# Pairwise bilinear products: x split into two parts in place of four, two fields per transpose, and a ring of thirteen tiles of x

## What was changed

x is split into one high and one low part per field (64 columns in place of 128), so a matmul against the identity transposes two neighbouring fields at once: 13 transposes per tile in place of 25. In the transposed tile one field of a pair lies in the upper 64 partitions and the other in the lower 64; ScalarE copies each half twice, to both halves of x_stack. The split of a tile goes in three pieces in place of four. The parts of x take half the SBUF, and the packed parts of W are kept elsewhere; in what is freed, the ring of x has thirteen tiles in place of nine, all loaded before the first store is issued. Tile 0 is stored in the nine pieces that tiles 1 and 2 had before (in place of seventeen), tile 1 in five, and all others in three.

```diff
-    SLOTS, T_BANKS, RING = 3, 2, 9
-
-    AHEAD, AFTER = 4, {7: (4, 5), 12: (6,), 16: (7, 8)}
+    SLOTS, T_BANKS, RING = 3, 2, 13
...
-    TURNS = [(8, 10, 7, 11), (9, 6, 12, 5), (13, 4, 14, 3), (15, 2, 16, 1), (17, 0, 18, 19), (20, 21, 22, 23), (24,)]
-    NT = len(TURNS)
...
-    PIECES = [(7, 12), (0, 7), (12, 19), (19, F - 1)]
+    TURNS = [(8, 10, 6, 12), (4, 14, 2, 16), (0, 18, 20, 22), (24,)]
+    HALVES = [(0, 0), (0, 1), (1, 1), (1, 0), (2, 1), (2, 0), (3, 0)]
...
+    PIECES = [(6, 14), (0, 6), (14, F - 1)]
...
-    THIRD = [(2, 7, 12), (5, 4, 7), (5, 12, 15), (9, 0, 4), (10, 15, F - 1)]
-    SECOND = [(2, 7, 12), (4, 5, 7), (4, 12, 14), (5, 4, 5), (5, 14, 15), (7, 2, 4), (9, 0, 2), (9, 15, 17), (10, 17, F - 1)]
-    FIRST = [(0, 8, 9), (0, 10, 11), (1, 7, 8), (1, 11, 12), (2, 9, 10), (3, 6, 7), (3, 12, 13), (5, 4, 5), (5, 14, 15),
-             (4, 5, 6), (4, 13, 14), (7, 2, 4), (7, 15, 17), (9, 0, 1), (10, 18, F - 1), (8, 1, 2), (8, 17, 18)]
+    SECOND = [(2, 7, 12), (5, 4, 7), (5, 12, 15), (9, 0, 4), (10, 15, F - 1)]
+    FIRST = [(2, 7, 12), (4, 5, 7), (4, 12, 14), (5, 4, 5), (5, 14, 15), (7, 2, 4), (9, 0, 2), (9, 15, 17), (10, 17, F - 1)]
...
-    USUAL_TURNS = [3, 2, 2, 2, 2, 2, 2, 2, 2, 3, 3]
+    USUAL_TURNS = [2, 2, 0, 0, 1, 2, 1, 1, 1, 2, 1]
...
-        return FIRST if t == 0 else SECOND if t in (1, 2) else THIRD if t == 3 else STORES
+        return FIRST if t == 0 else SECOND if t == 1 else STORES
...
-        x_parts = [sb(f"x_parts{h}", [P, F - 1, PARTS, D], fp32r) for h in range(2)]
+        x_parts = [sb(f"x_parts{h}", [P, F - 1, 2, D], fp32r) for h in range(2)]
...
-            src = x_sb[t % RING][:, lo:hi, :].unsqueeze(2).to_broadcast([P, hi - lo, 2, D])
-            return src, x_parts[t % 2][:, lo:hi, 0::2, :], x_parts[t % 2][:, lo:hi, 1::2, :]
+            return x_sb[t % RING][:, lo:hi, :], x_parts[t % 2][:, lo:hi, 0, :], x_parts[t % 2][:, lo:hi, 1, :]
...
             load_pack(sp, 1)
             load_x(sp, 1)
             load_pack(sp, 2)
             load_w(sp, 5)
-            for t in range(2, AHEAD):
+            for t in range(2, RING):
                 load_x(sp, t)
             for t in range(TILES):
-                for n, (u, lo, hi) in enumerate(stores_of(t)):
-                    if t == 0:
-                        for k in AFTER.get(n, ()):
-                            load_x(sp, k)
+                for u, lo, hi in stores_of(t):
...
-            def x_empty(t, c):
+            def stack(t, h):
...
+                c, odd = HALVES[h]
+                n = len(TURNS[c])
+                at = place[TURNS[c][0]]
+                half = P // 2
+                src = turned[(t * NT + c) % T_BANKS][odd * half:(odd + 1) * half, 0:n * P]
                 act.wait_ge(x_turned, t * NT + c + 1)
-                nc.scalar.activation(x_stack[:, at:at + n], turned[(t * NT + c) % T_BANKS][:, 0:n],
-                                     ACT.Copy).then_inc(x_stacked, 1)
+                for k in range(2):
+                    done = nc.scalar.activation(
+                        x_stack[k * half:(k + 1) * half, :].rearrange("p (f r) -> p f r", r=P)[:, at + odd:min(at + 2 * n, F - 1):2, :],
+                        src.rearrange("p (f r) -> p f r", r=P), ACT.Copy)
+                done.then_inc(x_stacked, 1)
...
             for t in range(1, TILES):
+                x_high(t + 1, 0)
                 x_high(t + 1, 1)
+                stack(t, 4)
+                copy(t, 1)
+                stack(t, 5)
                 x_high(t + 1, 2)
-                x_empty(t, 4)
-                copy(t, 1)
-                x_empty(t, 5)
-                x_empty(t, 6)
-                x_high(t + 1, 3)
-                x_empty(t + 1, 0)
+                stack(t, 6)
                 copy(t, 5)
-                x_empty(t + 1, 1)
-                x_high(t + 2, 0)
+                stack(t + 1, 0)
+                stack(t + 1, 1)
                 copy(t, 8)
-                x_empty(t + 1, 2)
-                x_empty(t + 1, 3)
+                stack(t + 1, 2)
+                stack(t + 1, 3)
...
-                done = nc.tensor.matmul(turned[j % T_BANKS][:, at:at + P], x_parts[t % 2][:, i, :, :].rearrange("p r d -> p (r d)"),
-                                        ident_r[:, :], start=True, stop=True)
+                done = nc.tensor.matmul(turned[j % T_BANKS][0:n, at:at + P], x_parts[t % 2][:, i:i + n // (2 * D), :, :]
+                                        .rearrange("p f r d -> p (f r d)"), ident_r[:, :], start=True, stop=True)
```

More of the change, by code:

```diff
@@ L70, in pairwise_bilinear_kernel @@
             ("unit", 4), ("unit", 5), ("parts", 8), ("unit", 6), ("parts", 9), ("unit", 7), ("unit", 8), ("unit", 9), ("unit", 10)]
-    TURNS = [(8, 10, 7, 11), (9, 6, 12, 5), (13, 4, 14, 3), (15, 2, 16, 1), (17, 0, 18, 19), (20, 21, 22, 23), (24,)]
-    NT = len(TURNS)
-    place = {i: n for n, i in enumerate(i for fields in TURNS for i in fields)}
-    turn_of = {i: c for c, fields in enumerate(TURNS) for i in fields}
-    PIECES = [(7, 12), (0, 7), (12, 19), (19, F - 1)]
+    TURNS = [(8, 10, 6, 12), (4, 14, 2, 16), (0, 18, 20, 22), (24,)]
+    HALVES = [(0, 0), (0, 1), (1, 1), (1, 0), (2, 1), (2, 0), (3, 0)]
+    NT, NH = len(TURNS), len(HALVES)
+    PAIR_AT = [i for pairs in TURNS for i in pairs]
+    place = {i + k: 2 * n + k for n, i in enumerate(PAIR_AT) for k in range(2)}
+    turn_of = {i + k: c for c, pairs in enumerate(TURNS) for i in pairs for k in range(2)}
+    stack_of = {i: HALVES.index((turn_of[i], i % 2)) for i in range(F - 1)}
+    PIECES = [(6, 14), (0, 6), (14, F - 1)]
     NP = len(PIECES)
@@ L90, in pairwise_bilinear_kernel @@
     HIGH, LOW = 0, 1
-    PACK_AT = [(1, 20, 0), (1, 12, 16), (0, 5, 9)]
     STORES = [(5, 4, 15), (9, 0, 4), (10, 15, F - 1)]
-    THIRD = [(2, 7, 12), (5, 4, 7), (5, 12, 15), (9, 0, 4), (10, 15, F - 1)]
-    SECOND = [(2, 7, 12), (4, 5, 7), (4, 12, 14), (5, 4, 5), (5, 14, 15), (7, 2, 4), (9, 0, 2), (9, 15, 17), (10, 17, F - 1)]
-    FIRST = [(0, 8, 9), (0, 10, 11), (1, 7, 8), (1, 11, 12), (2, 9, 10), (3, 6, 7), (3, 12, 13), (5, 4, 5), (5, 14, 15),
-             (4, 5, 6), (4, 13, 14), (7, 2, 4), (7, 15, 17), (9, 0, 1), (10, 18, F - 1), (8, 1, 2), (8, 17, 18)]
+    SECOND = [(2, 7, 12), (5, 4, 7), (5, 12, 15), (9, 0, 4), (10, 15, F - 1)]
+    FIRST = [(2, 7, 12), (4, 5, 7), (4, 12, 14), (5, 4, 5), (5, 14, 15), (7, 2, 4), (9, 0, 2), (9, 15, 17), (10, 17, F - 1)]
     CHUNKS = [(4, 15), (0, 4), (15, F - 1)]
     chunk_of = {i: c for c, (lo, hi) in enumerate(CHUNKS) for i in range(lo, hi)}
-    USUAL_TURNS = [3, 2, 2, 2, 2, 2, 2, 2, 2, 3, 3]
+    USUAL_TURNS = [2, 2, 0, 0, 1, 2, 1, 1, 1, 2, 1]
     WARM_UP = 16
     def stores_of(t):
-        return FIRST if t == 0 else SECOND if t in (1, 2) else THIRD if t == 3 else STORES
+        return FIRST if t == 0 else SECOND if t == 1 else STORES
     def chunk_stores(t, c):
@@ L146, in pairwise_bilinear_kernel @@
         b_sb = sb("b_sb", [B_ROWS, B_COLS], fp32)
-        b_rest = sb("b_rest", [B_ROWS, B_COLS], fp32)
         b_parts = sb("b_parts", [B_ROWS, 3, B_COLS], bf16)
@@ L197, in pack @@
         def pack(part, j):
-            half, at = PACK_AT[j][0], PACK_AT[j][1 + part]
-            return x_parts[half][:, at:at + BANK // P, :, :].rearrange("p f r d -> p (f r d)")
+            if j == PACKS - 1 and part == LOW:
+                return x_parts[1][:, PIECES[-1][0]:PIECES[-1][0] + BANK // (2 * D), :, :].rearrange("p f r d -> p (f r d)")
+            at = unit_at[SPREAD[-1] - 1 + j] + part * BANK
+            return W_stack[:, at:at + BANK]
         def load_pack(eng, j):
@@ L225, in _ @@
             load_w(sp, 5)
-            for t in range(2, AHEAD):
+            for t in range(2, RING):
                 load_x(sp, t)
             for t in range(TILES):
-                for n, (u, lo, hi) in enumerate(stores_of(t)):
-                    if t == 0:
-                        for k in AFTER.get(n, ()):
-                            load_x(sp, k)
+                for u, lo, hi in stores_of(t):
                     a, z = first_col(lo), first_col(hi)
-                    if t > 0 or not by_gps(t, u):
-                        sp.wait_ge(vec_done, vec_units(t, u))
-                    if t > 0 or by_gps(t, u):
+                    sp.wait_ge(vec_done, vec_units(t, u))
+                    if gps_units(t, u):
                         sp.wait_ge(gps_done, gps_units(t, u))
@@ L292, in _ @@
             x_low(1, 2)
-            x_low(1, 3)
             multiply(0, 8)
-            x_low(2, 0)
             pool.wait_ge(w_low_done, NW)
@@ L300, in _ @@
                 pool.wait_ge(x_in[t % RING], 16 * (t // RING + 1))
+                x_low(t + 1, 0)
+                multiply(t, 1)
                 x_low(t + 1, 1)
                 x_low(t + 1, 2)
-                multiply(t, 1)
-                x_low(t + 1, 3)
                 multiply(t, 5)
-                x_low(t + 2, 0)
                 multiply(t, 8)
@@ L338, in x_high @@
```

(127 more changed lines are left out.)

## The computation

```python
v_i = x[:, i_idx, :]
v_j = x[:, j_idx, :]
t = jnp.einsum('bpd,ped->bpe', v_i, W) + b[None, :, :]
return t * v_j          # (2048, 325, 32) in float32, 85.2 MB
```

## Baseline

| what | value |
|---|---|
| time, median of 3 runs | 245.43 us (245.39 to 246.28) |
| the profiled execution: time / span in the trace | 246.18 us / 244.4 us |
| busy: TensorE, VectorE, ScalarE, GpSimd | 211.1, 164.6, 145.4, 183.6 us |
| moved by DMA | 95.34 MB, mean 390 GB/s; 85.20 MB of it written |
| chain that ended last | PE 43%, DMA 32%, POOL 6% |

### Profiler output for the unedited kernel

How to read it: one execution, slowest core, us unless ns; L and a number is a source line. 1 busy time by engine, 2 the same in 40 slices (tenths; PEclk the granted TensorE clock), 3 DMA queues, 4 the chain that set the end, 5 groups by cost and what they waited for, 6 DMA issues and landing times.

```text
span 244.4 us, 3945 instructions
## 1 busy us (share of the span) xinstructions
PE 211.1 (86%) x1317; PEld 171.4 (70%) x1342; DVE 164.6 (67%) x328; ACT 145.4 (60%) x239; POOL 183.6 (75%) x164
## 2 busy tenths in 40 slices
PE   7898999999999999999699998989898989993000
PEld 2576888888888888878578786868687878762000
DVE  5885877878787878777557777767676867685000
ACT  4698876666667676766537675757567574621000
POOL 7012999999999999998939898897979797565000
PEclk9999999999999999999979999999999999999555
DMA  6998899999999999999999999999999999999940
GB/s 230 348 331 268 322 378 372 405 426 408 409 425 428 429 422 446 405 423 425 426 423 433 431 419 441 406 444 405 438 416 441 410 440 410 440 407 427 425 204 21
DMA packets 15048, 95.34 MB, mean 390 GB/s; under 512 B 2101, under 2 KB 3125, under 8 KB 11445
## 3 DMA queue, kind: packets, MB, share of 16 engines
q1 hardware_dynamic: 14757, 94.79, 94.5%
q10 hardware_dynamic: 272, 0.31, 0.4%
HBM read 9.82 MB, written 85.20 MB: 389 GB/s over the span
## 4 chain that ended last, share of the span: by engine, by line
PE 43%; DMA 32%; POOL 6%; issue 3%; DVE 3%; ACT 3%; POOLq 1%; SPq 1%; DVEq 0%
DMA out_dram<-out_sb 29%; PE slot L534 19%; PE slot L526 15%; PE turned L518 7%; POOL out_sb L282 6%; ACT t_sb L354 2%; DVE out_sb L443 2%; DMA b_sb<-in_L_rec_b_dram 2%; PE slot L564 2%; DMA bias_rows<-b_parts 1%; POOLq L127 1%; SPq L221 1%; DVE W_stack L428 1%; ACT W_stack L326 0%; ACT W_stack L317 0%
## 5 line engine op out<-in xcount | busy, mean ns | idle before, releaser
L443 DVE TENSOR_TENSOR out_sb<-slot,x_sb 128x544 f32<-128x544 f32 (+18 forms) x306 | 151.3, 553 | 56.0 <-PE slot L534 41.6
L534 PE MATMUL slot<-W_stack,x_stack 128*128 128x512 f32 (+15 forms) x560 | 141.7, 364 | 0.0
L282 POOL TENSOR_TENSOR out_sb<-t_sb,x_sb 128x768 f32<-128x768 f32 (+3 forms) x94 | 119.3, 1290 | 27.1 <-ACT t_sb L354 26.4
L526 PE MATMUL slot<-bias_rows,ones 128*128 128x512 bf16 (+1 forms) x311 | 105.0, 385 | 9.1 <-DVE out_sb L443 7.9
L534 PEld LDWEIGHTS slot<-W_stack,x_stack 128*128 128x128 f32 x560 | 98.2, 193 | 12.2
L518 PE MATMUL turned<-ident_r,x_parts 128*128 128x128 f32 x400 | 101.5, 324 | 0.7 <-DVE x_parts L423 0.7
L346 ACT ACTIVATE x_stack<-turned 128x512 fp32r<-128x512 f32 (+1 forms) x112 | 60.7, 551 | 44.6 <-PE turned L518 44.4
L518 PEld LDWEIGHTS turned<-ident_r,x_parts 128*128 128x128 f32 x400 | 76.0, 196 | 2.4 <-issue 1.1
L272 POOL TENSOR_TENSOR x_parts<-x_sb,x_parts 128x448 fp32r<-128x448 f32 (+2 forms) x60 | 62.0, 1048 | 12.1 <-ACT x_parts L338 11.9
L354 ACT ACTIVATE t_sb<-slot 128x1024 f32<-128x1024 f32 x47 | 48.3, 1027 | 25.0 <-PE slot L534 23.3
L526 PEld LDWEIGHTS slot<-bias_rows,ones 128*128 128x128 bf16 x336 | 31.2, 97 | 30.0 <-DVE out_sb L443 10.4
(11 more groups left out here) (19 smaller groups left out, 10.7 us busy)
## 6 DMA issues: line engine op xcount, KB each, us to landing
out_dram<-out_sb SPq DMA_DIRECT2D x12, 2816.0 KB, 17.5
out_dram<-out_sb SPq DMA_DIRECT2D x13, 1504.0 KB, 17.9
out_dram<-out_sb SPq DMA_DIRECT2D x13, 880.0 KB, 19.7
x_sb<-in_r_x_dram SPq DMA_DIRECT2D x16, 416.0 KB, 6.2
out_dram<-out_sb SPq DMA_DIRECT2D x3, 1280.0 KB, 9.0
out_dram<-out_sb SPq DMA_DIRECT2D x3, 720.0 KB, 7.4
out_dram<-out_sb SPq DMA_DIRECT2D x3, 576.0 KB, 10.3
out_dram<-out_sb SPq DMA_DIRECT2D x2, 784.0 KB, 8.9
```

The lines of the kernel that those rows point to most:

```text
L282: last = nc.gpsimd.tensor_tensor(out_sb[t % 2][:, a:a + w], t_sb[n % 2][:, at:at + w], x_sb[t % RING][:, i + 1:F, :].rearrange("p f d -> p ...
L443: last = nc.vector.tensor_tensor(out_sb[t % 2][:, a:a + w], slot[use_of(t, u) % SLOTS][:, at:at + w], x_sb[t % RING][:, i + 1:F, :].rearra ...
L526: nc.tensor.matmul(slot[use_of(t, u) % SLOTS][:, lo:hi], ones[:, n // 3, :], bias_rows[:, at:at + hi - lo], start=True, stop=False)
L534: done = nc.tensor.matmul(slot[use_of(t, u) % SLOTS][:, a:z], x_stack[:, place[i] * P:(place[i] + 1) * P], W_stack[:, unit_at[u] + a:unit_ ...
```

## Measured

New time over old: 1.0071, so slower.

The changed kernel takes 247.52 us (median of 7 runs, 247.01 to 249.09) against 245.86 us before (median of 7 as well, 245.39 to 246.28): a ratio of 1.0071, 95% interval 1.0054 to 1.0088. It is slower by 0.7%, where 2% faster was forecast. The profiled execution took 247.88 us, its span is 245.8 us.

The account below looks back on a forecast made before the run. The DMA queue was taken to bound the kernel from about 36 us on. Early loads worth 4.9 us, perhaps another microsecond from coarser stores, which a late first store may take back, led to 240.5 us, range 238 to 243.5.

Parts of the forecast that it names:

- the price of ScalarE: ScalarE, each tile: seven copies of 0.55 us become twelve of that size and two small ones, while the split halves.
- ScalarE's work per tile: ScalarE, each tile: 6.9 + 1.0 + 3.0 = 11 us, below 12.4 us of stores, so the queue should stay ahead.
- the DMA queue, not an engine, bounds the kernel before: From about 36 us on: the DMA queue is the bound, moving 428 GB/s between 72 and 90 us.
- the loads of x would fill the queue early: From 12 to 30 us: thirteen tiles of x fill the queue, bringing the missing 2.1 MB, worth 4.9 us.
- Units 0 to 2: Tile 0: these units are ready for one large store at about 25 us, until when the loads should last.
- coarser stores of tiles 1 to 3: Stores of tiles 1 to 3: larger pieces may give another microsecond.
- The way to slower: Tile pace: ScalarE, waiting on TensorE, takes about 13.8 us, the queue runs dry, about 249 us; chance of slower 0.08.

## Afterwards

### Why the prediction was wrong

The main cause: the changed kernel copies every transposed field twice, in halves of 64 partitions, and ScalarE takes as long for a half as for a whole (591 against 596 ns). Its copies cost 121.8 us in place of 60.7 us. They make 3.1 of the 6.7 us by which tile 0 ends late (38.7 us in place of 32.0), and a tile then takes 12.61 us, where 11.2 us were measured without the second copies. From 24 to 72 us the DMA queue runs short of stores: it moves 348 GB/s in place of 392, which loses 5.0 us where the early loads had won 2.3 us. With the second copies left out and all else as changed, the kernel took 242.57 us, and the queue moved 411 GB/s in that stretch; with them it takes 247.52 us.

The step that failed is the price of ScalarE. The prediction set 11 us of ScalarE's work per tile against 12.4 us of stores, concluded that the queue stays ahead, and put nothing on tile 0. Step by step:

- That the DMA queue, not an engine, bounds the kernel before, was right: its share is 1.00 from 24 to 72 us and 1.01 from 72 to 210 us, and the kernel before with all nine tiles of x loaded ahead and the coarser stores gained 1.2 us with no engine faster.
- That the loads of x would fill the queue early was right up to 24 us: 379 GB/s in place of 298 from 12 to 24 us. The term was mis-sized. From 12 to 30 us it was to bring 2.1 MB, or 4.9 us; measured are 6 us x (348 + 411 + 326) GB/s = 6.5 MB in place of 5.6, that is 0.9 MB or 2.2 us. Of the missing 1.2 MB, 0.5 MB are from 12 to 18 us, where the queue moved 348 and not 428 GB/s at a share of 0.99, and 0.6 MB from 24 to 30 us, where it ran dry and its share is 0.79.
- For tile 0 the prediction gave ScalarE no cost; it counted the extra copies for later tiles only. This failed first: in tile 0 ScalarE also prepares W, and the extra copies come on top. Units 0 to 2 were ready in time, as their large store went out at 23.1 us where about 25 us was forecast, but the next store followed only at 29.4 us, and from 29 to 30 us the queue moved nothing. Without the second copies in tile 0 alone, tile 0 ended at 35.6 us in place of 38.7 and the kernel took 244.11 us. That is 3.1 of the 6.7 us by which tile 0 ends late. In the other 3.6 us lies an idle time of ScalarE (2.85 us in that run), in which it waits for the second group of transposes. The new order of tile 0 puts these behind the first products of unit 1, and TensorE's clock is low there, which costs some 1.2 us by an estimate (last section). Another order was not tried.
- ScalarE's work per tile was put at 11 us and compared with 12.4 us of stores. Busy time came out at 11.66 us, in part because the 0.55 us taken for a copy was a mean over two forms and a copy of 512 columns takes 0.59 us. The rest of the 12.61 us are waits and small gaps within the tile. The comparison was the error that mattered: it asked whether ScalarE is slower than the queue, but with thirteen of the sixteen tiles of x already loaded a tile gives the queue little more than its 5.3 MB, 12.5 us at 425 GB/s. So at 12.61 us per tile compute never gets ahead: the queue's share is 0.77 from 36 to 48 us and 0.93 from 48 to 72 us. Such a gap isn't made good later, as from 72 to 210 us both kernels' queues are full, at 424 and 425 GB/s. With one copy in the later tiles alone they followed in 11.2 us until the queue held them, and the kernel took 244.38 us.
- That coarser stores of tiles 1 to 3 might give a microsecond had the wrong sign. With the finer pieces put back the changed kernel took 245.91 us, 1.6 us less, and the queue's share from 48 to 54 us was 1.02 in place of 0.88: while compute has no lead, a large store waits for its last unit and the queue for the store.
- The way to slower that the prediction named, ScalarE as the pace setter and a dry queue, is what happened, milder than priced: 12.61 us per tile and 247.5 us, where 13.8 us and 249 us stood. Its reason, that ScalarE waits on TensorE, had little part in it: ScalarE was busy 11.66 of the 12.61 us. It was given 8 chances in 100 on a margin of 1.4 us that held no term for waits. The kernel before with each copy split into two halves, where ScalarE does pace every tile at 13.47 us, took 252.57 us.

The gains of these runs do not add up. Leaving the second copies out of tile 0 gives 3.4 us and out of the later tiles 3.1 us, but out of all 5.0 us, with loads that started 2.1 us late in that run; that either one fills part of the same gaps would explain it, but was not shown apart from that delay. Shown are thus ScalarE's copies as the larger cause and the grain of the stores as a smaller one; how much of the late tile 0 is its new order stays open.

The Trainium skill, page "ScalarE: Activation LUTs", section "What ACT_TABLE_LOAD costs", states that an ACTIVATE runs at one element per cycle and lane. This trace agrees: 64 and 128 partitions of 512 columns each took 591 and 596 ns.

### What to carry to other kernels

Count instructions and columns, not bytes: cutting a copy into two of half the partitions doubled ScalarE's time for it here (60.7 to 121.9 us in the kernel before), and in the change the halved split gave ScalarE back only 13.6 us of that. An engine's work per tile just under the transfer time per tile is no margin: 11.66 us of work became 12.61 us per tile beside 12.5 us of transfer. What is needed is a lead that fills the queue after the start, so price the first tile by itself and add the waits. While there is no lead, store in small pieces.

### What the runs showed of the hardware that was not expected

In the run where GpSimd cleared half of x_stack at the start, VectorE's cast of 96 columns took 2.74 us in place of 0.21 us, beside GpSimd's 2.76 us memset and ending with it (8.56 and 8.49 us); the small DMA behind it and all later loads went out 2.1 us late. The Trainium skill, page "SBUF — State Buffer", section "SBUF: two separate sides", says of the port pair that VectorE and GpSimd share that it is an exclusive lock, held for a whole instruction while the other blocks; for VectorE this concerns instructions in a mode with two ports, or with two inputs in SBUF. This trace agrees, with its 2.74 us beside 2.76, though no run shows in which mode the cast ran.

TensorE, with fewer transposes, was busy 4.05 us of the 6 us from 6 to 12 us in place of 5.03, and from 13.68 to 15.87 us it stood idle, at the end for VectorE. Its granted clock was 0.82 from 12 to 18 us and 0.90 from 18 to 24 us, where it had been 1.00: from 16 to 19 us it was 0.50, the lower of its two levels (1.2 GHz), and before and after that the upper one (2.4 GHz). What brought the fall is not shown, as in the run where GpSimd cleared half of x_stack an idle time of the same 2.19 us was followed by none. What it cost tile 0 can be estimated: the first bias matmuls and products of unit 1 and the transposes behind them took 2.80 us at the lower level (15.87 to 18.67 us) and 1.56 us in that run at the upper one, 1.2 us less, and ScalarE waited for these transposes.
